# Where attention probabilities and values are transposed: TensorE, or VectorE blocks carried through memory

**Trace summary.** How to read it: one execution, slowest core, us unless ns; L and a number is a source line. 1 busy time by engine, 2 the same in 40 slices (tenths; PEclk the granted TensorE clock), 3 DMA queues, 4 the chain that set the end, 5 groups by cost and what they waited for, 6 DMA issues and landing times.

```text
span 2765.9 us, 41216 instructions
## 1 busy us (share of the span) xinstructions
PE 2744.7 (99%) x13424; PEld 2301.6 (83%) x13424; DVE 1674.1 (61%) x3380; ACT 1224.1 (44%) x2481; POOL 506.2 (18%) x676
## 2 busy tenths in 40 slices
PE   8999999999999999999999999999999999999999
PEld 7988888888888888888888888888888888888887
DVE  4446666666645666666644666666664566666665
ACT  3335444444324444444423544444442444444442
POOL 0002222222002222222100322222200222222210
PEclk9999999999999999999999999999999999999999
DMA  8532222222432222222243222222134222222223
GB/s 292 185 130 77 83 76 76 76 76 74 142 138 69 77 83 76 76 82 77 70 162 129 78 82 76 80 79 76 61 131 153 73 81 76 76 83 76 76 77 130
DMA packets 90400, 268.86 MB, mean 97 GB/s; under 512 B 9776, under 2 KB 23472, under 8 KB 89776
## 3 DMA queue, kind: packets, MB, share of 16 engines
q1 hardware_dynamic: 78624, 238.94, 25.2%
q10 hardware_dynamic: 11664, 28.49, 2.9%
HBM read 253.69 MB, written 14.75 MB: 97 GB/s over the span
## 4 chain that ended last, share of the span: by engine, by line
PE 97%; ACT 2%; DVE 1%; issue 0%; DMA 0%; DVEq 0%; ACTq 0%; SPq 0%
PE mm L574 25%; PE mm L575 25%; PE mm L576 25%; PE ob L574 3%; PE ob L576 3%; PE ob L575 3%; PE ptb L682 3%; PE ptb L576 1%; PE ptb L575 1%; PE ptb L574 1%; ACT probs L978 1%; PE sc L584 1%; PE sc L583 1%; PE ob L579 1%; PE sc L574 1%; PE sc L576 1%
## 5 line engine op out<-in xcount | busy, mean ns | idle before, releaser
L574 PE MATMUL mm<-hid,w_sb 128*128 128x512 f32 (+1 forms) x1776 | 706.3, 398 | 7.6 <-DVE hid L1244 7.6
L576 PE MATMUL mm<-hid,w_sb 128*128 128x512 f32 (+1 forms) x1776 | 691.6, 389 | 0.0
L575 PE MATMUL mm<-hid,w_sb 128*128 128x512 f32 (+1 forms) x1776 | 690.2, 389 | 0.0
L1202 POOL TENSOR_TENSOR turn<-turn,swap 128x512 f32<-128x512 f32 x160 | 276.3, 1727 | 1481.8 <-DVE swap L1277 1481.8
L1224 DVE TENSOR_TENSOR w_sb<-w_raw_sb,w_sb 128x1024 fp32r<-128x1024 f32 x395 | 507.2, 1287 | 48.0 <-ACT w_sb L905 47.4
L905 ACT CAST w_sb<-w_raw_sb 128x1024 fp32r<-128x1024 f32 x395 | 414.1, 1053 | 252.3 <-PE mm L576 214.8
L574 PE MATMUL mm<-wide,w_sb 128*128 128x512 f32 (+1 forms) x1208 | 463.6, 384 | 0.0
L575 PE MATMUL mm<-wide,w_sb 128*128 128x512 f32 (+1 forms) x1208 | 459.3, 380 | 0.0
L576 PE MATMUL mm<-wide,w_sb 128*128 128x512 f32 (+1 forms) x1208 | 457.0, 378 | 0.0
L576 PEld LDWEIGHTS mm<-hid,w_sb 128*128 128x128 f32 x1776 | 333.6, 188 | 71.1
L574 PEld LDWEIGHTS mm<-hid,w_sb 128*128 128x128 f32 x1776 | 334.0, 188 | 70.5 <-issue 7.6
(11 more groups left out here) (291 smaller groups left out, 3530.2 us busy)
## 6 DMA issues: line engine op xcount, KB each, us to landing
w_raw_sb<-stream SPq DMA_DIRECT2D x369, 512.0 KB, 3.2
w_raw_sb<-formed SPq DMA_DIRECT2D x36, 512.0 KB, 4.4
acc<-x ACTq DMA_DIRECT2D x4, 2048.0 KB, 8.2
out<-acc ACTq DMA_DIRECT2D x32, 256.0 KB, 2.3
w_raw_sb<-w_rows SPq DMA_DIRECT2D x13, 512.0 KB, 6.8
probs<-u_rows SPq DMA_DIRECT2D x10, 512.0 KB, 3.4
probs<-x ACTq DMA_DIRECT2D x15, 256.0 KB, 5.6
swap<-x ACTq DMA_DIRECT2D x10, 256.0 KB, 3.3
```

The costliest lines, as they stand in the source:

```text
L574: nc.tensor.matmul(bank, w_hi_ap, x_hi_ap, start=start, stop=False, skip_group_check=True)
L575: nc.tensor.matmul(bank, w_hi_ap, x_lo_ap, start=False, stop=False, skip_group_check=True)
L576: return nc.tensor.matmul(bank, w_lo_ap, x_hi_ap, start=False, stop=stop, skip_group_check=True)
L1202: nc.gpsimd.tensor_tensor(turn[:, s, :], turn[:, s, :], swap[:, s, :], ALU.add).then_inc(rope_sum, 1)
```

**Starting point.**

| what | value |
|---|---|
| median of 3 runs | 2768.25 us (2767.95 to 2768.74) |
| the profiled execution's own time | 2767.68 us |
| its span | 2765.9 us |
| TensorE busy | 2744.7 us, 99% |
| VectorE busy | 1674.1 us, 61% |
| ScalarE busy | 1224.1 us, 44% |
| GpSimd busy | 506.2 us, 18% |
| granted TensorE clock, mean | 1.0 |
| moved by DMA | 268.86 MB, mean 97 GB/s |

**Task.**

```python
qkv = jnp.einsum('bsh,oh->bso', hidden_states, Wqkv)
xq = _apply_rope(xq, cos, sin)
xk = _apply_rope(xk, cos, sin)
scores = jnp.einsum('bqhd,bkhd->bhqk', xq, xk) * scale
scores = jnp.where(causal[None, None, :, :], scores, jnp.float32(-1e+30))
probs = jax.nn.softmax(scores, axis=-1)
out = jnp.einsum('bhqk,bkhd->bqhd', probs, xv).reshape(b, s, N_HEADS * HEAD_DIM)
attn_output = jnp.einsum('bsd,hd->bsh', out, Wo)
```

**Modification.** For seven of the eight groups of a chunk TensorE no longer transposes the probabilities. VectorE transposes each 32 by 32 block in place of that into a buffer (`turned`); one transfer writes the buffer to memory (`turned_rows`), and four transfers read it back into `probs`, each for 32 partitions. ScalarE and VectorE then split the block from `probs`. The values of all groups go the same way (`v_raw`, `v_rows`). The transfers are issued on SyncE's queue, in between the loads of weight tiles, whose loop is written out for it. The attention products come one half step later, and ScalarE and VectorE do their work in another order. The last group of a chunk keeps TensorE's transposes of probabilities.

```diff
-        probs = sb("probs", [P, CS, QT, HG, SEQ])
+        probs = sb("probs", [P, CS, QT, QT, HG, P])
+        turned = sb("turned", [P, 3 * CHUNK])
...
+        def keys_of(n, h):
+            b, qt = n // QT, n % QT
+            return probs[:, b, qt, 0:qt + 1, h, :]
+        def turned_at(n):
+            qt = n % QT
+            return turned[:, qt * CHUNK:(2 * qt + 1) * CHUNK] if qt == 0 else turned[:, CHUNK:3 * CHUNK]
+        def v_by_token():
+            return v_raw[:].rearrange("p (a t j) -> p t a j", a=4, t=TT)
+        def by_quarter(ap):
+            return ap.rearrange("p (a h j) -> p h a j", a=4, h=HG)
...
+            def load_stream(c, n0, n):
+                s = n % RING
+                sp.wait_ge(w_lo[s], c * rounds + n0 + n // RING + (FORM_ROUNDS + 1))
+                sp.dma_start(w_raw_sb[:, s, :], tile_of_stream(n0 * RING + n)).then_inc(w_raw[s], 16)
+            def move_out(sec, n, ahead=0):
+                sp.wait_ge(turned_32, sec.value("turned", ahead + n + 1))
+                cols = (n % QT + 1) * CHUNK
+                sp.dma_start(turned_rows[n][:, 0:cols], turned_at(n)).then_inc(moved_out, 16)
+            def move_in(sec, n, ahead=0):
+                b, qt = n // QT, n % QT
+                sp.wait_ge(moved_out, sec.value("turned", ahead + n + 1) * 16)
+                cols = (qt + 1) * CHUNK
+                for k in range(4):
+                    keys = slice(32 * k, 32 * k + 32)
+                    src = turned_rows[n][:, 0:cols].rearrange("(a i) (t b x) -> b i t a x", a=4, b=4, x=P)[k]
+                    dst = probs[keys, b, qt, 0:qt + 1, :, :]
+                    sp.dma_start(dst, src).then_inc(moved_in, 16)
+            def move_v(sec):
+                sp.wait_ge(v_turned, sec.value("v_turned", 1))
+                sp.dma_start(v_rows, v_raw[:]).then_inc(v_out, 16)
+                sp.wait_ge(v_out, sec.value("v_turned", 1) * 16)
+                for k in range(4):
+                    src = v_rows.rearrange("(a i) (b x) -> b i a x", a=4, b=4)[k]
+                    sp.dma_start(v_raw[32 * k:32 * k + 32, :].rearrange("p (a x) -> p a x", a=4), src).then_inc(v_in, 16)
...
-                with sp.Fori(1, FORMED_AT // RING) as i:
-                    for s in range(RING):
-                        load(c, i, s, tile_of_stream(i * RING + s))
+                pre = Section("pre", c)
+                for n in range(RING, TILES["pre"] + 9):
+                    load_stream(c, 0, n)
+                move_v(pre)
+                for n in range(2):
+                    move_out(pre, n)
+                    move_in(pre, n)
+                def first_tiles(sec, n0):
+                    move_out(sec, 2)
+                    load_stream(c, n0, TILES["pre"] + 9)
+                    move_in(sec, 2)
+                    move_out(sec, 3)
+                    move_in(sec, 3)
+                with sp.Fori(0, BODIES - 1) as g:
+                    sec = Section("body", c, g)
+                    first_tiles(sec, g * (TILES["body"] // RING))
+                    for n in range(10, 18):
+                        load_stream(c, g * (TILES["body"] // RING), TILES["pre"] + n)
+                        if n == 13:
+                            move_v(sec)
+                    for n in range(2):
+                        move_out(sec, n, 4)
+                        move_in(sec, n, 4)
+                    load_stream(c, g * (TILES["body"] // RING), TILES["pre"] + 18)
+                first_tiles(Section("body", c, BODIES - 1), (BODIES - 1) * (TILES["body"] // RING))
+                for n in range(10, 14):
+                    load_stream(c, (BODIES - 1) * (TILES["body"] // RING), TILES["pre"] + n)
+                move_v(Section("body", c, BODIES - 1))
...
-            def attend(sec, i):
-                b, (kt, qt) = i // 3, BLOCKS[i % 3]
+            def attend(sec, i, used=False):
+                b, kt, qt = BLOCKS[i]
                 pe.wait_ge(ptb_read, sec.value("ptb_read", i + 1))
                 if kt == 0:
                     pe.wait_ge(o_read, sec.value("o_read", b * QT + qt - 1))
@@ -692,13 +786,8 @@
                                p_t[:, i % 2, 0, :], p_t[:, i % 2, 1, :], kt == 0, kt == qt)
                 if kt == qt:
                     last.then_inc(o_ready, 1)
-            def turn_v(sec, out_n, ordinal):
-                pe.wait_ge(mm_read, sec.value("mm_read", out_n + 1))
-                pe.wait_ge(ptb_read, sec.value("ptb_read", ordinal))
-                for t in range(TT):
-                    last = nc.tensor.transpose(ptb[:, t * P:(t + 1) * P], v_raw[:, t * P:(t + 1) * P], ident)
-                last.then_inc(ptb_ready, 1)
+                elif used:
+                    last.then_inc(p_used, 1)
...
             def body(sec, tiles=KT):
                 for step in range(12):
                     qkv(sec, step // 2, step % 2, 0, 0)
-                    if 1 <= step <= 6:
-                        attend(sec, step - 1)
-                    if step <= 5:
-                        turn_probs(sec, step)
+                    if 2 <= step <= 7:
+                        attend(sec, step - 2, used=True)
                 pe.wait_ge(o_read, sec.value("o_read", 4))
                 for i in range(tiles):
                     for half in range(2):
                         project_half(sec, i, half)
                         if 6 <= 2 * i + half < 14:
                             scores(sec, 2 * i + half - 6, 0)
-                    if i == 0:
-                        turn_v(sec, 5, 6)
...
+            def moved_hi(sec, i):
+                if i in (2, 4, 5):
+                    act.wait_ge(o_ready, sec.value("o_ready", i // 2 if i < 5 else 3))
+                if i == 3:
+                    act.wait_ge(p_used, sec.value("p_used", 1))
+                b, kt, qt = BLOCKS[i]
+                act.wait_ge(moved_in, sec.value("turned", b * QT + qt + 1) * 64)
+                nc.scalar.copy(p_t[:, i % 2, 0, :], probs[:, b, qt, kt, :, :].rearrange("p h j -> p (h j)")
+                               ).then_inc(ptb_hi, 1)
+            def v_hi(sec):
+                act.wait_ge(v_in, sec.value("v_turned", 1) * 64)
+                nc.scalar.copy(v_tok[:, 0, :, :].rearrange("p t (a j) -> p t a j", a=4), v_by_token()).then_inc(ptb_hi, 1)
...
+                act.wait_ge(mm_ready, sec.value("mm_ready", 0))
+                split_hi(sec, 4)
+                moved_hi(sec, 0)
+                moved_hi(sec, 1)
                 rope_swap(sec, 0, 0)
-                probs_hi(sec, 1)
-                write_o_hi(sec, 0)
-                split_hi(sec, 4)
-                probs_hi(sec, 2)
+                split_hi(sec, 5)
+                write_o_hi(sec, 0, moved=True)
+                moved_hi(sec, 2)
                 write_rope_hi(sec, 0, 0)
                 rope_swap(sec, 1, 1)
-                probs_hi(sec, 3)
-                write_o_hi(sec, 1)
-                split_hi(sec, 5)
-                probs_hi(sec, 4)
-                write_o_hi(sec, 2)
+                moved_hi(sec, 3)
+                split_hi(sec, 6)
+                write_o_hi(sec, 1, moved=True)
+                moved_hi(sec, 4)
                 write_rope_hi(sec, 1, 1)
                 rope_swap(sec, 2, 2)
-                probs_hi(sec, 5)
-                split_hi(sec, 6)
-                write_o_hi(sec, 3)
+                write_o_hi(sec, 2, moved=True)
+                moved_hi(sec, 5)
+                split_hi(sec, 7)
                 write_rope_hi(sec, 0, 2)
                 rope_swap(sec, 3, 3)
-                split_hi(sec, 7)
+                write_o_hi(sec, 3, moved=True)
+                split_hi(sec, 8)
                 write_rope_hi(sec, 1, 3)
                 rope_swap(sec, 4, 4)
-                split_hi(sec, 8)
                 write_rope_hi(sec, 0, 4)
                 split_hi(sec, 9)
-                v_hi(sec, 6, 0)
                 act.wait_ge(mm_ready, sec.value("mm_ready", 6))
                 split_hi(sec, 10)
                 act.wait_ge(mm_ready, sec.value("mm_ready", 8))
                 split_hi(sec, 11)
+                v_hi(sec)
                 act.wait_ge(mm_ready, sec.value("mm_ready", 10))
                 split_hi(sec, 12)
                 softmax_exp(sec, 0)
...
+            def turn_probs(sec, n, ahead=0):
+                b, qt = n // QT, n % QT
+                dve.wait_ge(p_ready, sec.value("p_ready", n + 1 + (ahead - CS * QT if sec.kind == "body" else 0)))
+                dve.wait_ge(moved_out, sec.value("turned", max(ahead + n - 1, 0)) * 16)
+                dve.sem_inc(passed, 1)
+                for kt in range(qt + 1):
+                    dst = turned_at(n)[:, kt * CHUNK:(kt + 1) * CHUNK].rearrange("p (b h j) -> p h b j", b=4, h=HG)
+                    last = nc.vector.transpose(dst, probs[:, b, qt, kt, :, :].rearrange("p h (b i) -> p h b i", b=4))
+                last.then_inc(turned_32, 1)
+            def moved_lo(sec, i):
+                b, kt, qt = BLOCKS[i]
```

(209 more changed lines are left out.)

**Effect.** Run time went down by 1.6%.

| | before | after |
|---|---|---|
| median of 4 runs | 2768.10 us (2767.36 to 2768.74) | 2721.39 us (2719.47 to 2728.37) |
| ratio, 95% interval | | 0.9836 (0.9818 to 0.9853) |
| the profiled execution's own time | 2767.68 us | 2721.72 us |
| its span | 2765.9 us | 2719.8 us |

The kernel became 46.7 us faster, 1.6%. This is the page of the changed kernel: busy times, then the DMA share and packets, then the chain that ended last.

What follows compares the result with a forecast made beforehand. The prediction took TensorE, busy for 99% of the span, to bound the kernel. Its terms were 2768 - 88 + 24 + 28 = 2732 us, lowered to 2725 us as likeliest, with a range of 2690 to 2765 us.

Steps and rivals of the forecast that it cites:

- what left TensorE: Transposes of 168 probability blocks (73.9 us) and 32 turns of values (14.1 us) leave TensorE: together 88 us gained.
- the loss in the first bodies: In each chunk's first body, TensorE waits 6 to 8 us for the last query block, some 28 us in all.
- the loss in the later bodies: In 24 steady groups the last block lands about when TensorE wants it; 1 us allowed for each, 24 us.
- 52 us in its terms: Waiting expected to come back on TensorE: 24 us in steady groups and 28 us in the chunks' first bodies.
- The strongest way to the other side: Small pieces contend with the weight stream; each round trip takes 4 us more in all 28 groups: near 2792 us.

**Why the prediction came out as it did.**

The forecast was 2725 us and the time is 2721.39 us. The mechanism was right, but that the two lie so close is partly luck. The terms of the forecast gave 2732 us, 11 us too much: it priced what left TensorE 9 us too low, the loss in the first bodies some 5 us too high and the loss in the later bodies 3 us too low. It then went down to 2725 us because the allowance for the later bodies might be too large, and that allowance was too small.

A turn here is four transposes of 128 by 128 on TensorE, for one block of probabilities or for the values of a group; a body is one pass of the loop, seven to a chunk, and holds seven turns.

The main cause of the gain is that 200 turns left TensorE, which works without a pause through the groups. With TensorE's turns put back unused, and the moving kept, a later body (the second to the seventh of a chunk) took 66.82 us as before and the kernel 2783.51 us; with the loads not waiting for their store (they then read other data of the same size) a later body took 63.44 us, without a wait. That is 3.38 us for seven turns, 0.48 us each, and would be 97 us for 200. The prediction took the 0.44 us that the chain of waits shows for a turn, 88 us: this term of the sum was 9 us too small. A part of the difference can be seen in the run with the turns put back: the product right behind a turn takes 0.48 us, where others take 0.39 us. The Trainium skill, in TensorE: Matmul & The Clock Gate, Part 4, has about 275 ns for one transpose of 128 by 128 (bf16) within a kernel; the trace before has 272 ns for float32, and it shows why that is no price: four of them overlap to 0.44 us.

About 50 us of this come back. The prediction had 52 us in its terms and 45 us by its final number.

- In the later bodies it allowed 1 us each, on the ground that the last block arrives about when TensorE wants it. The measured loss is 64.6 less 63.44, 1.1 us each, 27 us in 24 bodies, and in the bodies looked at it lies mostly at the products of the last query block. The cause is the serial chain of store, landing and loads on one queue: with loads that do not wait for their store these waits are gone and the kernel takes 2690.64 us, 30.8 us less. What the prediction did not have is that the last two query blocks are normalised 1.7 us later (GpSimd takes 5.9 us for them, not 4.1 us); without the chain this costs nothing, as it is as late in that run. The stores land in 2.2 to 2.7 us (medians), sooner than the 4.2 us that was taken for them, but the four loads of a block hold the queue for 1.7 to 2.6 us more, which stands in none of its figures; together the way from normalised to landed took 15.7 us in the body shown, near the 16.7 us that it reckoned with. The Trainium skill, DMA: Bandwidth & Descriptors, Rules for kernel authors, advises to issue a transfer early and to wait for it late, so that its fixed cost is hidden; the trace agrees, since here the wait comes at once and the 2.2 to 2.7 us are not hidden.
- In the first body of a chunk it expected 6 to 8 us of waiting for the last block, 28 us in all. This is the step that failed. Its own figures give less: a block split 18 us after its normalisation at 228.5 us, and wanted seven steps of 3.43 us after 220 us, is some 3 us late. What is lost is about 23 us: 19 us in the four first bodies (60.3 us each, by GpSimd's first normalisations, against 58.9 us before less 3.4 us of turns), and 4 us in the opening stages. And it is lost elsewhere: TensorE waits 3.5 us for the first block, whose low part VectorE writes only after it has turned the last query block; then TensorE's clock falls from 2.4 to 1.2 GHz for 3.4 us, 1.7 us more. The wait for the last block, which was to cost 6 to 8 us, is at most 0.5 us there. With loads that do not wait for their store the first wait stays (3.4 us); with those loads and the low part of the first block written before the last turn it is 1.6 us, the clock holds, and the kernel takes 2681.34 us. With that swap of VectorE's steps alone it takes 2726.12 us: the store of the next block takes the wait over.
- The strongest way to the other side, small pieces contending with the weights, did not come: loads of weights land in 3.6 us, not 3.2 us, and TensorE waits for none of them. With all bytes moved and no wait for stores, a later body has no wait. The price put on it does not fit its words either: 4 us for each of 28 groups on top of the 52 us would give 2844 us; 2792 us leaves the 52 us out.

VectorE's added 157 us cost nothing by their amount, but their order did in the first bodies. With the loads not waiting and the low part written earlier the kernel takes 2681.34 us, about 10 us more than the 2671 us that 97 us would give. Some 6 us of these lie in the first bodies (56.9 us each against 55.5 us) and some 4 us in the opening stages, where the first normalisation of a chunk comes later than before; what holds it up there was not tested.

**What to carry to other kernels.**

A turn through memory was paid here in latency, not in bytes (105 MB more were moved): count the chain store, landing, issue of the loads, landing for all blocks in the order of the one queue, and compare it with the shortened pace of the engine that was relieved, not with the old one. When work moves to another engine, look at its order for a step that is ready but stands behind a wait for something later. One cause can stand behind another: writing the first block's low part earlier gave nothing by itself (2726 us against 2721 us), since the next block then held TensorE, and 9.3 us once the loads no longer waited for their store.

**What the runs showed of the hardware.**

- VectorE turns 128 by 512 float32 values by blocks of 32 by 32 in 0.70 us (168 times, 668 to 714 ns), as long as its other work of that size (0.69 us). The Trainium skill, VectorE: DVE Perf Modes, The three transpose paths, has it that this path makes only blocks of 32 by 32; the trace agrees in that a store and four loads for each query block do the rest here. Four loads of 64 KB hold the queue for 1.7 us and four of 128 KB for 2.6 us, that is 0.43 and 0.6 us for one load in pieces of 512 B, against 0.34 us (median) for one of 512 KB in rows of 4 KB.
- The same subtraction took 680 to 693 ns when it read from PSUM, and 647 to 1411 ns (mean 884) when both its inputs lay in SBUF; GpSimd's last normalisation grew from 1.84 us to 2.80 us in the later bodies. The GPSIMD Engine Reference of the Trainium skill, Specifications, tells that GpSimd and VectorE contend where a VectorE operation has two SBUF inputs; these durations agree with it, but no run here separates the two engines.
- In the first bodies TensorE's clock fell to 1.2 GHz (granted clock 0.5), mostly for 3.4 us and once for 6.8 us, with waits of 3.4 to 3.5 us in all eight cases, and behind one of 2.5 us in three of four chunks. Behind a wait of 1.6 us that stood alone it held in all four chunks; where a wait of 2.0 to 2.4 us followed soon, it fell in three of four. So waits of much the same length, 2.0 to 2.5 us, were followed by a fall in six of eight cases.
